# Attention and recurrent block: state parts with both value halves, a ring of four, a different order of steps and start

### What does this kernel compute?

```python
# first block (L0_xattn), tokens H = 256, 16 heads of 16; ctx = ctx_2048, latents = x
h = concatenate([ctx, latents], axis=1)
q = latents @ q_w + q_b;  kv = (h @ kv_w + kv_b).reshape(b, p + k_len, NH, DH, 2)
attn = where(mask, einsum('bkhd,bnhd->bhkn', q, kv[..., 0]) / DH, -inf)
attn = softmax(attn);  out = einsum('bhkn,bnhd->bkhd', attn, kv[..., 1]) @ out_w + out_b + latents
x = gelu(rmsnorm(out) @ mlp_w1 + mlp_b1) @ mlp_w2 + mlp_b2 + latents
# second block (L1_xattn), B, L, C = 64, 64, 256, 32 heads of S = 8; state = ctx_2048
xa = ln(x);  sx = shift(xa) - xa                       # shift: one token back, first from the state
t = tanh((xa + sx * maa_x) @ maa_w1);  mw, mk, mv, mr, mg = einsum(t, maa_w2)
xw, xk, xv, xr, xg = xa + sx * (maa_* + m*)
w = exp(-exp(time_decay + tanh(xw @ decay_w1) @ decay_w2))
r, k, v, g = xr @ Wr.T, xk @ Wk.T, xv @ Wv.T, silu(xg @ Wg.T)
def step(s, inp):                                       # scanned over the 64 tokens
    a = k_l[..., :, None] * v_l[..., None, :]
    out = einsum('bhs,bhst->bht', r_l, faaaa * a + s)
    return a + w_l[..., None] * s, out
y = head_norm(outs) * gn_w + gn_b                       # mean and variance over each head's 8
x = x + y * g @ Wo.T
xc = ln(x);  xk2, xr2 = xc + shift_diff(xc) * fmaa_k, ... * fmaa_r
x = x + sigmoid(xr2 @ fWr.T) * (square(relu(xk2 @ fWk.T)) @ fWv.T)
```

### What was edited?

A state part now holds one feature chunk, one value row index and both value halves, so one transfer with rows of 4 KB feeds it (64 transfers, not 128). The ring has four parts, and TensorE folds four parts at a time, all of one chunk. The mask lives inside the attention buffer, which frees its space, and the reciprocal of the sums is written in place. The weights of q and k are loaded first and alone, the value bias product moves from the start to the first output projection, and 44 small bf16 matmuls run on TensorE while the first loads are under way. The scale and bias of the head norm move from ScalarE (`gn_out`, removed) into two VectorE operations, and the factor 0.5 into the weights of Wo. A table load of ScalarE is chosen along the list, with a set that serves both neighbours where there is one. The list of steps is another one, and the idle matmuls (`warm`) have other places and counts.

```diff
 MIX = 32
 DEC = 64
-NV, NST = 2, 3
+NV, NST = 2, 4
...
 MIXES = "wkvrg"
 SLOT = dict(cent=0, sq=1, xxx=2, w=0, k=1, v=2, r=3, g=0, ruk=3)
-PARTS = [(c, jc, 2 * jh) for jc in range(DC) for c in range(DC) for jh in range(2)]
+PARTS = [(c, j) for c in range(DC) for j in range(JG)]
 NPART = len(PARTS)
...
 PER = dict(
-    h_loaded=16, x_loaded0=16, x_loaded1=16, x_loaded2=16, mask_loaded=16, state_loaded0=16, state_loaded1=16, v_spread0=128, v_spread1=128, stored=16,
+    h_loaded=16, x_loaded0=16, x_loaded1=16, x_loaded2=16, mask_loaded=16, state_loaded0=16, state_loaded1=16, v_spread0=64, v_spread1=64, stored=16,
...
-        "wkv0": ["y0"], "wkv2": ["y1"], "gvar": ["gvar"], "wo": ["wo0", "wo1"], "ln2_mean": ["mean2"], "ln2_var": ["var2"],
+        "wkv0": ["y0", "y1"], "gvar": ["gvar"], "wo": ["wo0", "wo1"], "ln2_mean": ["mean2"], "ln2_var": ["var2"],
         "fr": ["fr0", "fr1"], "fk": ["fk0", "fk1"], "fv": ["fv0", "fv1"]}
 for _i in range(4):
...
-WARM = [10, 13, 10, 3, 7, 2, 4, 11, 2]
+WARM = [2, 5, 3, 22, 6, 2, 5, 6, 2, 5, 11, 3]
...
-    "s0_centre:5 rsq:5 q:6 rms:5 k0:6 mlp1_0:5 wkv1:4 mlp1_1:5 v1:6 mlp1_2:5 mlp1_3:5 spread6:4 inv_rms:5 kv4:4 "
-    "q_out:6 k1:6 v0_out:6 wkv2:4 add_y0:4 scan4:4 seed5:4 seed6:4 score0:6 mlp2_0:5 scan5:4 read4:4 kv5:4 read5:4 "
-    "mlp2_1:5 gelu0:5 kv6:4 seed7:4 scan6:4 read6:4 gelu1:5 gelu2:5 gelu3:5 k0_out:6 k1_out:6 v1_out:6 kv7:4 scan7:4 "
-    "x1_0:5 read7:4 max0:6 x1_1:5 x1_sum:5 add_y1:4 wkv3:4 ln1_mean:5 ln1_cent:5 exp0:6 recip0:6 ln1_sq:5 gn_sq:4 "
...
+    "rsq_sum:5 gate_g:4 scan1:4 read0:4 scan2:4 norm:5 read1:4 spread6:4 rg_tanh:4 fr_tanh:3 rsq:5 fk_sq:3 inv_rms:5 "
+    "scan3:4 spread7:4 v0_out:6 kv4:4 read2:4 read3:4 x3:3 v1_out:6 bonus_v:4 seed4:4 kv5:4 scan4:4 gelu0:5 mask:6 "
+    "q_out:6 gelu1:5 seed5:4 scan5:4 read4:4 read5:4 seed6:4 scan6:4 seed7:4 scan7:4 read6:4 x1_0:5 read7:4 kv6:4 "
+    "x1_1:5 gelu2:5 kv7:4 gelu3:5 k0_out:6 k1_out:6 mlp2_0:5 k1:6 x1_sum:5 max0:6 add_y0:4 add_y1:4 ln1_cent:5 "
+    "seed0:5 recip0:6 max1:6 sq1_sum:5 ysq_sum:4 seed1:5 mlp2_1:5 seed2:5 ln1_norm:5 recip1:6 score0:6 wkv1:4 seed3:5 "
...
+SETS = {"ln": ("natural_log_exp_and_others",), "exp": ("natural_log_exp_and_others", "exp_and_others"),
+        "tanh": ("exp_and_others", "gelu_apprx_tanh_and_others"), "gelu": ("gelu_apprx_tanh_and_others",)}
+NEEDS = {"inv_rms": "ln", "ln1_rstd": "ln", "gn_rstd": "ln", "ln2_rstd": "ln", "decay_exp": "exp", "maa1_tanh": "tanh",
+         "dec_tanh": "tanh", "rg_tanh": "tanh", "fr_tanh": "tanh",
+         **{f"exp{_i}": "exp" for _i in range(NCH)}, **{f"gelu{_i}": "gelu" for _i in range(4)}}
+LOADS, _first, _sets = {}, None, []
+for _g, _n in RUN:
+    if _n in NEEDS:
+        _both = [x for x in _sets if x in SETS[NEEDS[_n]]]
+        if not _both:
+            _first, _both = (_g, _n), SETS[NEEDS[_n]]
+        _sets = _both
+        LOADS[_first] = _sets[0]
...
         nmax = sb("nmax", [P, 2, R, CB * DC])
         psums = sb("psums", [P, 2, R, CB * DC])
-        precip = sb("precip", [P, 2, R, CB * DC])
+        precip = psums
         attn = sb("attn", [P, GB, DC, T])
+        attn_flat = attn[:, :, :, :].rearrange("p b c t -> p (b c t)")
+        mask_i = attn_flat[:, 0:N].bitcast(I32).rearrange("p (b t) -> p b t", b=GB)
+        mask_b = attn_flat[:, N + N // 2:2 * N].bitcast(BF16).rearrange("p (b t) -> p b t", b=GB)
         rsq = attn[:, :, :, :].rearrange("p b c t -> p (b c t)").rearrange("p (c n) -> p c n", c=DC)
         resid = qx[:, 0, :, :, :].rearrange("p b a t -> p (b a t)").rearrange("p (c n) -> p c n", c=DC)
...
             return st[:, (NPART * g + n) % NST, :, :]
...
+        def folds(unit):
+            return 0 if unit < 0 else DC * (unit // JG + 1)
         def walk(steps):
...
                 sp.dma_start(state[:, g % 2, :], state_in[:, bass.ds(g * ST_ALL, ST_ALL)]).then_inc(s[f"state_loaded{g % 2}"], 16)
...
+            a = W_AT["v"][0]
+            sp.dma_start(wt[:, 0:a], weights[:, 0:a]).then_inc(s["qk_loaded"], 16)
+            load_h(0)
             sp.dma_start(cols[:, :], vectors).then_inc(s["cols_loaded"], 16)
-            load_h(0)
-            sp.dma_start(wt[:, 0:W_CUT[1]], weights[:, 0:W_CUT[1]]).then_inc(s["w_loaded0"], 16)
             sp.dma_start(con[:, :], consts).then_inc(s["const_loaded"], 16)
+            sp.dma_start(wt[:, a:W_CUT[1]], weights[:, a:W_CUT[1]]).then_inc(s["w_loaded0"], 16)
             load_mask(0)
             load_xres(0)
...
             def spread(n):
-                c, jc, j0 = PARTS[n]
+                c, j = PARTS[n]
                 buf = n % NV
-                def step(g):
-                    sp.wait_ge(s["v1_ready"], at("v1_ready", g, jc + 1))
+                row = RH * j + HH * c
+                def step(g):
+                    sp.wait_ge(s["v1_ready"], at("v1_ready", g, 2))
                     hold(sp, "kv_ready", at("kv_ready", g, n - NV + 1))
-                    for j in range(2):
-                        row = RH * (j0 + j) + HH * c
-                        src = v_sb[row:row + HH, jc, :]
-                        sp.dma_start(vb[:, buf, j, :],
-                                     bass.AP(tensor=src.tensor, offset=src.offset,
-                                             ap=[list(src.ap[0]), [0, S], list(src.ap[1])])).then_inc(s[f"v_spread{buf}"], 16)
+                    src = v_sb[row:row + HH, :, :].rearrange("p c n -> p (c n)")
+                    sp.dma_start(vb[:, buf, :, :].rearrange("p c n -> p (c n)"),
+                                 bass.AP(tensor=src.tensor, offset=src.offset,
+                                         ap=[list(src.ap[0]), [0, S], list(src.ap[1])])).then_inc(s[f"v_spread{buf}"], 16)
                 return step
...
                 sp.dma_start(out[:, :, bass.ds(g * N, N)], kk[:, :, :]).then_inc(s["stored"], 16)
...
-            walk({"load_keys": keys, "load_resid": resid, "next_state": next_state, "store": store,
+            walk({"load_keys": keys, "load_mask": masks, "load_resid": resid, "next_state": next_state, "store": store,
                   **{f"spread{n}": spread(n) for n in range(NPART)}})
             sp.wait_ge(s["stored"], 16 * NG)
...
                 return mm
...
-            hold(pe, "cols_loaded", 16)
-            hold(pe, "w_loaded0", 16)
-            for c in range(DC):
-                mm = dense(banks[0][:, c:c + 1], w("o"), c, lambda kc: col("v_b", kc))
-            mm.then_inc(s["vb_full"], 1)
-            hold(pe, "outb_ready", 1)
+            hold(pe, "ones_ready", 1)
+            for _ in range(44):
+                nc.tensor.matmul(banks[7][:, 0:P], ones_bf[:, :], ones_bf[:, :], start=True, stop=True)
+            hold(pe, "qk_loaded", 16)
+            def value_bias(t):
+                hold(pe, "cols_loaded", 16)
+                hold(pe, "w_loaded0", 16)
+                for c in range(DC):
+                    mm = dense(t[:, c:c + 1], w("o"), c, lambda kc: col("v_b", kc))
+                mm.then_inc(s["vb_full"], 1)
...
             def q_mm(g):
...
             def out_mm(g):
+                if g == 0:
+                    free(pe, "out1", g)
+                    value_bias(tile("out1", g))
                 pe.wait_ge(s["attn_ready"], at("attn_ready", g, NCH))
                 for c in range(DC):
                     free(pe, f"out{c}", g)
+                    if c == 1:
+                        hold(pe, "outb_ready", 1)
                     dense(tile(f"out{c}", g)[:, :], w("o"), c, lambda kc: attn[:, :, kc, :]).then_inc(s["out_full"], 1)
...
                 mm.then_inc(s["bonus_full"], 1)
...
-            def wkv(m):
-                def step(g):
-                    c, jc, _ = PARTS[2 * m]
+            def wkv(c):
+                def step(g):
                     if c == 0:
-                        free(pe, f"y{jc}", g)
-                    pe.wait_ge(s["rs_ready"], at("rs_ready", g, 2 * m + 2))
-                    for n in (2 * m, 2 * m + 1):
-                        for j in range(2):
-                            band = slice(RH * (PARTS[n][2] + j), RH * (PARTS[n][2] + j + 1))
-                            mm = nc.tensor.matmul(tile(f"y{jc}", g)[band, :], fold[:, c, :], part(g, n)[:, j, :],
+                        for jc in range(DC):
+                            free(pe, f"y{jc}", g)
+                    pe.wait_ge(s["rs_ready"], at("rs_ready", g, JG * (c + 1)))
+                    for jc in range(DC):
+                        for j in range(JG):
+                            mm = nc.tensor.matmul(tile(f"y{jc}", g)[RH * j:RH * (j + 1), :], fold[:, c, :], part(g, JG * c + j)[:, jc, :],
                                                   start=(c == 0), stop=(c == DC - 1))
-                    mm.then_inc(s["folded"], 1)
+                        mm.then_inc(s["folded"], 1)
                 return step
...
             def gn_rstd(g):
-                table("natural_log_exp_and_others")
+                table("gn_rstd", g)
```

(104 more changed lines are left out.)

### What does the profiler show before the change?

The page is one execution under the profiler, slowest core; times in us unless marked ns, Lnnn a source line. Parts: engine busy times, 40 slices in busy tenths (PEclk is TensorE's granted clock), DMA queues, the critical chain, the costliest instruction groups (busy, mean ns, idle before and its releaser), DMA issues. The chain is left out here.

```text
span 1097.6 us, 14793 instructions
## 1 busy us (share of the span) xinstructions
PE 978.9 (89%) x5156; PEld 497.4 (45%) x5156; DVE 794.2 (72%) x1062; ACT 610.0 (56%) x1677; POOL 424.3 (39%) x292
## 2 busy tenths in 40 slices
PE   6799799979998899979998799988999889979676
PEld 3545454445434544354444454444444553423443
DVE  1532549977896778866779769768797779978952
ACT  3854865397336874296634874467642985246022
POOL 0410473247232483227332373324631267216300
PEclk9999899999999999989998999989999989989899
DMA  8200144313451063322442035500741027307500
GB/s 300 72 1 1 49 56 64 57 47 46 55 77 49 1 96 50 50 68 37 59 84 65 1 40 64 108 14 1 107 69 19 2 31 115 51 0 96 76 2 19
DMA packets 28186, 60.39 MB, mean 55 GB/s; under 512 B 2928, under 2 KB 4048, under 8 KB 27728
## 3 DMA queue, kind: packets, MB, share of 16 engines
q1 hardware_dynamic: 28112, 59.45, 31.2%
HBM read 21.69 MB, written 4.19 MB: 24 GB/s over the span
## 5 line engine op out<-in xcount | busy, mean ns | idle before, releaser
L1370 POOL TENSOR_TENSOR st<-vb,k_sb 128x1008 f32<-128x1008 f32 x64 | 165.0, 2589 | 274.2 <-PE bank L714 202.3
L1338 POOL TENSOR_TENSOR work<-work,precip 128x512 f32<-128x512 f32 x128 | 133.0, 1066 | 286.1 <-DVE precip L1083 285.9
L824 ACT ACTIVATE work<-bank,nmax 128x128 f32<-128x128 f32 x512 | 179.5, 409 | 73.3 <-DVE nmax L1074 41.5
L1246 DVE TENSOR_TENSOR_SCAN st<-wsh,st 128x512 f32<-128x512 f32 x128 | 188.6, 1518 | 6.7 <-POOL st L1370 5.7
L824 ACT ACTIVATION_READ_ACCUMULATOR work<-bank,nmax 128x1 f32 x512 | 127.3, 249 | 0.0
L1348 POOL TENSOR_TENSOR ring<-ring,xa 128x512 f32<-128x512 f32 x80 | 100.8, 1291 | 53.4 <-DVE ring L1182 47.7
L487 PE MATMUL bank<-kT,wt 128*128 128x512 f32 x256 | 113.9, 596 | 1.6 <-DVE kT L1140 1.5
L487 PE MATMUL bank<-ring,wt 128*128 128x512 f32 x256 | 115.0, 597 | 0.1
L603 PE MATMUL bank<-work,wt 128*128 128x512 f32 x256 | 112.7, 595 | 0.0
L1074 DVE TENSOR_REDUCE nmax<-bank 128x4 f32<-128x512 f32 x128 | 79.3, 680 | 32.1 <-PE bank L543 32.0
L1257 DVE TENSOR_TENSOR st<-st,r_sb 128x1024 f32<-128x1024 f32 x64 | 95.5, 1503 | 0.5
(11 more groups left out here) (130 smaller groups left out, 1473.3 us busy)
## 6 DMA issues: line engine op xcount, KB each, us to landing
vb<-v_sb SPq DMA_DIRECT2D x128, 256.0 KB, 6.2
h<-in_tokens SPq DMA_DIRECT2D x8, 1024.0 KB, 5.6
x<-in_xres SPq DMA_DIRECT2D x8, 512.0 KB, 7.7
result<-xr SPq DMA_DIRECT2D x8, 512.0 KB, 7.2
wt<-in_weights SPq DMA_DIRECT2D x1, 2656.0 KB, 20.5
mask_i<-in_mask SPq DMA_DIRECT2D x8, 256.0 KB, 6.1
wt<-in_weights SPq DMA_DIRECT2D x1, 2048.0 KB, 14.8
wt<-in_weights SPq DMA_DIRECT2D x1, 1024.0 KB, 7.4
```

The costliest lines, as they stand in the source:

```text
L824: e = nc.scalar.activation(prob[:, r, i, :], tile(f"score{ch}{r}", g)[:, i * KEYS:(i + 1) * KEYS], ACT.Exp, bias=nmax[:, ch % 2, r, i:i + ...
L1246: scan = nc.vector.tensor_tensor_scan(part(g, n)[:, j, :], wsh[:, c, :, :].rearrange("p b t -> p (b t)"), part(g, n)[:, j, :], 0.0, ALU.mu ...
L1338: nc.gpsimd.tensor_tensor(prob[:, r, :, :], prob[:, r, :, :], precip[:, ch % 2, r, :].unsqueeze(2).broadcast_to([P, CB * DC, KEYS]), ALU.m ...
L1370: nc.gpsimd.tensor_tensor(part(g, n).rearrange("p j (b t) -> p j b t", b=GB)[:, :, :, 1:T], spread[:, :, :, 0:T - 1], k_of, ALU.mult).then ...
```

### What were the times without the change?

| quantity | value |
|---|---|
| time, median of 3 runs (lowest to highest) | 1102.54 us (1100.74 to 1103.86) |
| the profiled execution: its time, its span | 1099.41 us, 1097.6 us |
| TensorE (PE) busy | 978.9 us (89%) |
| TensorE weight load (PEld) busy | 497.4 us (45%), beside PE |
| VectorE (DVE) busy | 794.2 us (72%) |
| ScalarE (ACT) busy | 610.0 us (56%), 77.0 us of it 60 table loads |
| GpSimd (POOL) busy | 424.3 us (39%) |
| mean granted clock of TensorE | 0.965 of full speed |
| PE busy and clock, 330 to 460 us (a middle stretch) | 120.53 of 130 us, 0.99 |
| PE busy and clock, 0 to 10 us | 0.54 of 10 us, 1.00 |
| PE busy and clock, 1020 to 1060 us | 28.74 of 40 us, 0.87 |
| PE busy and clock, 1080 to 1098 us | 11.30 of 18 us, 0.88 |
| transfers `vb<-v_sb` | 128, median 6.2 us from issue to landing |

### What was expected?

TensorE was taken to bound the kernel, busy 978.9 of 1097.6 us. Gains of 5 us (start), 0.8 and 3 us (head norm) and 2 us (ring and order) were summed to 11 us, giving 1091 us, range 1074 to 1106.

### What happened to the run time?

Slower: a run takes 1.4% more time than it did.

| quantity | before | after |
|---|---|---|
| time, median of 3 runs | 1102.54 us | 1121.20 us (1120.84 to 1121.20) |
| ratio to before, 95% interval | | 1.0141 [1.0102, 1.0180] |
| the profiled execution: time, span | 1099.41, 1097.6 us | 1121.20, 1119.4 us |
| TensorE busy, idle | 978.9, 118.7 us | 989.8, 129.6 us |
| at half clock (1.2 GHz); TensorE busy in it | 76.3; 65.0 us | 108.2; 85.2 us |

The change made the kernel slower by 1.4%; the forecast was 1091 us, 1074 to 1106. The two medians alone stand at 1.017, inside the interval of the ratio. The traces differ by 21.8 us of span, more than the 15 to 19 us between the times, since the profiled execution of before took 1099.41 us; sums from a trace hold for that execution. Every other engine has less to do. TensorE, which bounds the kernel, has more idle time and more of its work at half clock.

A forecast was written before the change was run, and what follows sets the result against it.

The forecast's parts named there:

- ring and order together: State stage, its folds and the new step order: fewer waits for read parts against a serial gap, counted as 2 us gained.
- none of its useful work is removed: TensorE overall: its useful work stays, so only its 119 us of idle time and its slow-clock stretches can shrink.
- The start, 5 us: Kernel start: value bias product moved, half the weights asked for first, full clock perhaps sooner; together 5 us gained.
- the moved product and the smaller transfer: Kernel start: moving the value bias product saves 2.1 us, asking first for 0.5 MB of weights about 2 us.
- The 1 us more for a full clock that comes sooner: Early matmuls after the start: they may find the full clock sooner, counted as 1 us gained.
- The head norm, 0.8 us at the end and 3 us elsewhere: Head norm on VectorE alone: 0.8 us off the final chain, 3 us off output projection waits in the other groups.
- The reads, part of the 2 us: TensorE's waits for read parts, 15.7 us, may fall with fewer folds; counted within the 2 us for ring and order.
- half as many spread transfers relieve only engines that do not bound: Spread transfers of the state stage: halving them relieves engines that do not bound the kernel; no size of its own.
- The other side: Two long folds per group: TensorE waits 2 us more each, 16 times, about 1125 us; chance of slower overall 0.13.

### Why was the prediction wrong?

**The main cause.** The change was forecast 1% faster, at 1091 us, and came out 1.4% slower, at 1121.2. TensorE bounds the kernel, and it waited longer for PSUM banks, the eight buffers that take its results: 43.2 us against 17.7, nearly all of the difference ahead of the score products (25.6 against 4.1), which take four of the eight banks at once. The banks are given out by the places of steps in the common order list, and the change brought a new list. A bank wait is one that ends when another engine has read an older result out of the bank. With every engine's order left alone and the banks given out by measured drain times, the changed kernel took 1111.64 us, a ratio of 1.0066 against 1.0141 to the kernel before: about half of the loss. The reverse holds too: the kernel before, with the order of every engine kept and other banks, took 1140.13 us against 1109.24, 2.8% more. What makes the other half is not shown.

**The rest.** Some of it is probably the order of the last group: with two steps moved there and one group of idle matmuls taken out that held up a bank, the changed kernel took 4.2 us less, by ratios whose intervals overlap (1.0103 [1.0081, 1.0125] and 1.0141 [1.0102, 1.0180]). This overlaps with the banks too, since one wait of 8.0 us is in both. What the profile shows beside it is the clock. In the traces the changed kernel with banks by drain times spans 13.5 us more than before (the times on one chip differ by 7.3 us), and 11 of them are work at half clock (87.0 us busy in it against 65.0), 7.4 of these 11 before the first MLP of the first group. That MLP started at 77.5 to 78.5 us in all four runs with the new list, with the banks redone too (78.3), and at 72.3 to 73.9 us in the four runs with the old order and the new start. The same kernel with either list shows it most plainly, 78.5 against 73.9 us, and 78.3 against 73.0 with the banks redone in both: the new list loses some 5 us up to there whatever the banks, and whether they are carried to the end no run shows. A third candidate are the transfers: GpSimd's state products waited 199.2 us for the rows of v (65.7 before; 198.0 with the banks redone), VectorE's scans 31.8 us for those products (5.7 before), and its mask step 15.5 us for the mask, which now shares the attention buffer (1.2 before). No run took away the half clock, the first group's order or these transfers alone, so their shares are read from the traces and not shown by a run.

**The parts were paid for by the list.** The forecast put ring and order together at 2 us gained. With all of the change but its order list the kernel took 1171.63 us, and 1139.73 with its banks given out by measured drain times. TensorE waited 122 to 123 us for operands in both, against 84 before. The reason is that GpSimd's fifth state product of each group waits until four parts are read and folded: with folds of two parts under the same order the operand waits were 88.7 us, though the time stayed at 1172.71, because the folds then took 64.8 us in place of 38.7. The new list brings the operand waits to 77.5 us. It serves first to repay the parts, so the two had to be weighed one against the other, not as one small gain.

**What TensorE's work is.** The forecast said that none of its useful work is removed and that only idle time and slow clock can move. The net held, in the other direction: the span's 21.8 us more are 10.9 us of idle time, 10.1 us of half clock and 0.8 us of other work. The 4.2 us of small matmuls that the change adds at the start are within that net.

**The start, 5 us.** Right in kind, too large. The first projection began at 7.72 us in place of 11.55, close to the 4.1 summed for the moved product and the smaller transfer, though what it waited for last was the transfer of the tokens. The 1 us more for a full clock that comes sooner had the wrong sign: up to the first MLP TensorE worked 15.7 us at half clock, against 3.2 before, and 6.8 with the new start alone. With the new start alone the kernel took 1101.52 us against 1106.01, 3.1 us less by the ratio: of the 4.6 us by which the projections came earlier there, 2.0 were left at the first MLP, which waits on the chain of attention. In the changed kernel that MLP started at 78.5 us, 3 us later than before.

**The head norm, 0.8 us at the end and 3 us elsewhere.** The last one took 2.79 us in place of 3.55, as summed. The output projection's waits for it fell by 10.5 us, more than the 3 forecast; the new order has a share in this that was not taken apart.

**The reads, part of the 2 us.** TensorE's waits for read parts fell from 15.7 to 7.2 us, as was thought possible. That half as many spread transfers relieve only engines that do not bound stays open: twice as large, they became what GpSimd waits for most ahead of its state products, as told above.

**The other side, and the step that failed.** The way to a slower kernel was put at the folds, 2 us more for each of sixteen, 1125 us. The time came near that by luck, and the place was wrong: the waits at the folds fell, and the waits rose at the score products, for banks. The step that failed is the term of the sum for ring and order together, 2 us gained. It counted waits for operands alone, which did fall (84.3 to 77.5 us), and put what a new list does to the banks at nothing; bank waits rose by 25.5 us. The kernel and the diff held both sides of it: `_free` ranks the banks by list positions, and both `y` banks are now taken at the first fold and held to the end of the state stage. How much of the bank waits each of the two makes was not taken apart.

**The clock.** In the traces many stretches at half clock stand at or behind TensorE's longer waits, though not every such wait has one (the wait of 2.7 us that ends at 196.6 us has none). In the wait of 4.24 us from 492.2 us the granted clock fell to 0.5 at 495.8 us, and the next score products took 2.09 us in place of 1.17. The Trainium skill says of this gate, in TensorE: Matmul & The Clock Gate, section 'What's actually happening', that "the default state is throttled, and activity releases the throttle"; for this wait the trace agrees, as the clock came back to 1.0 at 502.6 us, after TensorE had been busy 6.13 of the 6.80 us at half clock.

### What carries over to other kernels?

In a kernel that is bound by TensorE and rotates many results through eight banks, the bank assignment is a tuning parameter of its own: the same orders on all engines gave times 2.8% apart (1109.24 and 1140.13 us). Whoever changes an order list, or how long a result is held, should sort TensorE's waits into those for operands and those for drains, and give out the banks by measured drain times before judging the list. What a wait is worth depends on the wait behind it: in the changed kernel 27 us of bank waits less gave 8 us, as operand waits rose by 16; with all of the change but its order list 30 us less gave about 29, as operand waits stayed at 122 to 123 us.

### What did the runs show of the hardware?

Matmuls with 32 output columns run side by side when they fall in different bands. Their starts in one fold of four parts of the changed kernel were 0.00, 0.01, 0.01, 0.02, then 0.45 us, four at a time; with the same parts folded two at a time they were 0.00, 0.01, then 0.45, 0.46, then 0.88 us, two at a time. The 256 matmuls of all folds then took 63.8 us against 33.8. The Trainium skill says in TensorEngine Tiling (Array Packing), section 'Key Properties', that different tiles can load weights and multiply in parallel, and in its section 'Available Configurations' lists 128×32 as four tiles; the trace agrees, as four matmuls start within 0.02 us. So in this kernel the order of the loop over bands made nearly a factor of two, with the number of matmuls the same.
